# Five shared-expert tiles ahead of the routed jobs and three behind them, slot numbers ahead of expert numbers

## The diff under test

Group 0 now has three tiles, group 1 two, group 2 three, so that five tiles run before the routed jobs and three behind. The buffers of the gated products are laid out anew to hold the wider last group. In the slot computation the three operations that find each job's expert move behind the slot numbers into a function of their own, `ways`, which runs after one more gating. The down product's bank now alternates from the fifth tile on, and VectorE's order at the end is six additions of gathered tiles, one shared tile, two gathered tiles, two shared tiles.

```diff
-BASE_FIRST = 6
+BASE_FIRST = 5
-GROUPS = ((0, 4), (4, 6), (6, 8))
+GROUPS = ((0, 3), (3, 5), (5, 8))
...
-    later_aT = aT[:, :, :, :].rearrange("p a k c -> p (a k c)").rearrange("p (k n) -> p k n", k=FT)
+    later_aT = aT[:, :, :, :].rearrange("p a k c -> p (a k c)")
+    spare_act = av[:, :, :].rearrange("p a n -> p (a n)")
     def base_aT(u, k):
-        return first_aT[:, k, :] if u == 0 else later_aT[:, (k + 3 * (u - 1)) % FT, :]
+        if u == 0:
+            return first_aT[:, k, :]
+        if u == 1:
+            return later_aT[:, k * 2 * P:(k + 1) * 2 * P]
+        wide = 3 * P
+        if k < 4:
+            at = (k + 2) % 4 * wide
+            return later_aT[:, at:at + wide]
+        return spare_act[:, (k - 4) * wide:(k - 3) * wide]
...
             if job == 1:
-                pe.wait_ge(f_slots, 1)
+                pe.wait_ge(f_slots, 2)
...
-                last = mm(dn[par][:, 0:HID], aT[0:rows, par, k, :], wdn[0:rows, e, k, :], start=k == 0, stop=k == FT - 1)
+                last = mm(dn[(par + BASE_FIRST) % 2][:, 0:HID], aT[0:rows, par, k, :], wdn[0:rows, e, k, :], start=k == 0, stop=k == FT - 1)
...
-            link(v.tensor_tensor(grid[:, :, :], ends.rearrange("p (a e) -> p a e", a=1).to_broadcast([P, SLOT_TILES, EXPERTS]),
-                                 tile_no.rearrange("p (m a) -> p m a", a=1).to_broadcast([P, SLOT_TILES, EXPERTS]), ALU.is_le))
-            link(v.tensor_reduce(out=expf[:, :], in_=grid[:, :, :], axis=mybir.AxisListType.X, op=ALU.add))
-            link(v.tensor_scalar(expi[:, :], expf[:, :], float(EXPERTS - 1), None, ALU.min))
...
+        def ways():
+
+            link(v.tensor_tensor(grid[:, :, :], ends.rearrange("p (a e) -> p a e", a=1).to_broadcast([P, SLOT_TILES, EXPERTS]),
+                                 tile_no.rearrange("p (m a) -> p m a", a=1).to_broadcast([P, SLOT_TILES, EXPERTS]), ALU.is_le))
+            link(v.tensor_reduce(out=expf[:, :], in_=grid[:, :, :], axis=mybir.AxisListType.X, op=ALU.add))
+            v.tensor_scalar(expi[:, :], expf[:, :], float(EXPERTS - 1), None, ALU.min).then_inc(f_slots, 1)
...
         place()
-        for b in range(3, FT):
+        base_gated(0, 3)
+        ways()
+        for b in range(4, FT):
             base_gated(0, b)
...
-        for k in range(BACK_EARLY // 2):
+        for k in range(6):
             add_back(k)
         add_base(JOBS + BASE_FIRST, BASE_FIRST)
-        for k in range(BACK_EARLY // 2, BACK_EARLY):
+        for k in range(6, BACK_EARLY):
             add_back(k)
-        add_base(JOBS + BASE_FIRST + 1, BASE_FIRST + 1)
+        for n in range(BASE_FIRST + 1, TT_N):
+            add_base(JOBS + n, n)
```

More of the change, by code:

```diff
@@ L1788, in tensor_program @@
         block(1, 1)
-        for n in range(4):
+        for n in range(*GROUPS[0]):
             base_down(0, n)
@@ L1798, in tensor_program @@
         products(0)
-        base_down(1, 4)
-        base_down(1, 5)
+        for n in range(*GROUPS[1]):
+            base_down(1, n)
         products(1)
@@ L2071, in keep_routed @@
             dve.wait_ge(y_out[par], 16 * use + 1)
-            v.tensor_copy(yb[par][:, :], dn[par][:, 0:HID]).then_inc(f_y, 1)
+            v.tensor_copy(yb[par][:, :], dn[(par + BASE_FIRST) % 2][:, 0:HID]).then_inc(f_y, 1)
             dve.wait_ge(f_y, m + 1)
@@ L2101, in vector_program @@
         gated(0, 0, (0,))
-        add_base(4, 4)
-        add_base(5, 5)
+        for n in range(*GROUPS[1]):
+            add_base(n, n)
         gated(0, 0, (1,))
```

## The computation

```python
x = x + _L0_ffn_ref(_layernorm(x, axis=-1), ...)

def _L0_ffn_ref(x, gate_w, base_gate_up, base_down, expert_gate_up, expert_down):
    ...
    base_y = _silu_mul_mlp(xt, base_gate_up, base_down)          # shared expert, I = 704
    rw = jax.nn.softmax(xt @ gate_w.T, axis=-1)
    top_w, top_e = jax.lax.top_k(rw, TOP_K)                      # 2 of 8
    top_w = top_w / top_w.sum(axis=-1, keepdims=True)
    combine = (jax.nn.one_hot(top_e, E) * top_w[..., None]).sum(1)
    g, u = jnp.split(jnp.einsum('th,ehi->eti', xt, expert_gate_up), 2, axis=-1)
    out = jnp.einsum('eti,eih->eth', _silu(g) * u, expert_down)
    return jnp.einsum('eth,te->th', out, combine) + base_y
```

## Baseline

| | before |
|---|---|
| median of 3 executions | 913.33 us (904.8 to 916.46) |
| profiled execution: time, span | 920.24 us, 918.5 us |
| mean granted clock of TensorE, as a share of full speed | 0.91 |
| TensorE matmul busy | 830.7 us (90%) |
| VectorE busy | 518.9 us (56%) |
| ScalarE busy | 415.4 us (45%) |
| GpSimd busy | 343.8 us (37%) |
| the chain that ended last: TensorE | 67% of the span |

### One profiled run, no edit

The page is one execution under the profiler, slowest core; times in us unless marked ns, Lnnn a source line. Parts: engine busy times, 40 slices in busy tenths (PEclk is TensorE's granted clock), DMA queues, the critical chain, the costliest instruction groups (busy, mean ns, idle before and its releaser), DMA issues.

```text
span 918.5 us, 16141 instructions
## 1 busy us (share of the span) xinstructions
PE 830.7 (90%) x5468; PEld 601.0 (65%) x5469; DVE 518.9 (56%) x1277; ACT 415.4 (45%) x907; POOL 343.8 (37%) x654
## 2 busy tenths in 40 slices
PE   4779799999999999999999896866999999999993
PEld 3344486686776876866866775753566666666672
DVE  3666448768888887888888873564511111111114
ACT  2658756556665656656666362113212222222220
POOL 1146358358367465654672581003330000000005
PEclk9889879779989899799799796896999999999997
DMA  7613242141140141031211211009554100110104
GB/s 187 149 30 86 47 123 56 24 103 25 24 127 13 29 111 22 27 104 25 39 38 25 52 41 29 2 24 376 208 205 164 35 31 26 34 33 24 34 23 132
DMA packets 107618, 66.30 MB, mean 72 GB/s; under 512 B 65120, under 2 KB 98976, under 8 KB 107552
## 3 DMA queue, kind: packets, MB, share of 16 engines
q1 hardware_dynamic: 100160, 59.52, 24.0%
q0 software_dynamic: 1536, 4.20, 1.5%
q10 hardware_dynamic: 5856, 1.73, 0.8%
HBM read 50.84 MB, written 14.58 MB: 71 GB/s over the span
## 4 chain that ended last, share of the span: by engine, by line
PE 67%; ACT 4%; POOL 3%; DVE 3%; DMA 3%; issue 2%; SPq 0%; ACTq 0%; DVEq 0%
PE bank L1693 12%; PE bank L637 8%; PE bank L1772 7%; PE bank L683 5%; PE bank L1710 4%; PE bank L794 3%; PE bank L745 3%; PE bank L760 3%; PE bank L721 2%; PE bank L719 2%; PE bank L759 2%; PE bank L1732 2%; PE bank L645 2%; PE bank L764 2%; PE bank L1763 2%
## 5 line engine op out<-in xcount | busy, mean ns | idle before, releaser
L1133 DVE SCALAR_TENSOR_TENSOR y<-bank,cwh,y 128x510 f32<-128x510 f32 (+2 forms) x240 | 177.1, 743 | 48.5 <-ACT y L887 44.4
L637 PE MATMUL bank<-xnT,wbuf 128*128 128x512 f32 x320 | 159.0, 621 | 6.2 <-DVE y L1133 6.2
L1693 PE MATMUL bank<-f_wgu,f_xgT 128*128 x368 | 118.7, 466 | 0.0
L1441 POOL TENSOR_TENSOR term<-inv,blk 128x126 f32<-128x126 f32 (+22 forms) x248 | 87.4, 352 | 47.1 <-DMA blk<-a_blocks 28.3
L2147 POOL DMA_INDIRECT f_back<-slots_y,f_slot x16 | 15.4, 960 | 222.1 <-DMA slots_y<-f_yb 217.0
L1444 POOL TENSOR_TENSOR inv<-inv,term 128x126 f32<-128x126 f32 (+22 forms) x248 | 91.1, 367 | 19.4
L637 PEld LDWEIGHTS bank<-xnT,wbuf 128*128 128x128 f32 x320 | 56.5, 195 | 63.2 <-issue 50.7
L1693 PEld LDWEIGHTS bank<-f_wgu,f_xgT 128*128 128x128 f32 x368 | 66.3, 190 | 37.2 <-issue 7.7
L2049 DVE TENSOR_TENSOR f_act<-f_sg,bank 128x352 f32<-128x352 f32 x46 | 24.0, 521 | 109.5 <-PE bank L1693 109.5
L1857 ACT ACTIVATE f_sg<-bank 128x352 f32<-128x352 f32 x46 | 21.3, 463 | 123.9 <-PE bank L1693 123.9
L887 ACT ACTIVATE y<-bank,cwh 128x512 f32<-128x512 f32 x80 | 54.9, 686 | 36.1 <-PE bank L637 33.8
(11 more groups left out here) (222 smaller groups left out, 1570.5 us busy)
## 6 DMA issues: line engine op xcount, KB each, us to landing
f_wgu<-in_exp_gu SPq DMA_DIRECT2D x8, 1408.0 KB, 9.3
f_wdn<-in_exp_dn SPq DMA_DIRECT2D x8, 640.0 KB, 10.5
dr<-sums SPq DMA_DIRECT2D x16, 256.0 KB, 4.5
ex<-sums SPq DMA_DIRECT2D x16, 256.0 KB, 4.4
blk<-a_blocks SPq DMA_DIRECT2D x32, 128.0 KB, 2.7
slots_x<-oT SPq DMA_DIRECT2D x24, 128.0 KB, 1.9
f_xg<-slots_x SPq DMA_DIRECT2D x24, 128.0 KB, 2.0
slots_y<-f_yb SPq DMA_DIRECT2D x23, 128.0 KB, 1.7
```

Source lines behind the costliest of these rows:

```text
L637: last = mm(bankA[p % 2][:, :], wbuf[A.par][:, kt, wblk, :], xnT[:, kt, (p % 2) * 512:(p % 2 + 1) * 512], start=kt == 0, stop=kt == 1)
L1133: v.scalar_tensor_tensor(out=y[p % 2][:, :, k:], in0=src[:, :, 0:SEQ - k], scalar=cwh[A.par][:, cb, 3 - k:4 - k], in1=y[p % 2][:, :, k:], ...
L1441: g.tensor_tensor(step_term, inv[:, 0:r, j:j + 1].to_broadcast([P, r, k]), blk[:, j:j + 1, j + 1:].to_broadcast([P, r, k]), ALU.mult).then ...
L1693: last = mm(gu[c][:, 0:FFH], xgT[par][:, k, :], wgu[:, e, k, at:at + FFH], start=k == 0, stop=k == 1)
```

## Timing with the edit

Run time went up by 0.9%.

The kernel after took 920.56 us (median of 10 executions, 917.05 to 926.05), the kernel before 913.33 us beside it (median of 10, 904.8 to 918.41). The ratio is 1.009, 95% interval 1.0059 to 1.0121: slower by 5.4 to 11 us, 7 us in the medians. That is outside the predicted range, on the side of the rival given there (917).

A forecast was written before the change was run, and what follows sets the result against it. Two chains of small steps were taken to set the time: slots, scatters and fetch before the first expert job, gathers and additions at the end. -4.1 + 4.5 = +0.4 us, giving 913.5 us, range 906 to 919.

The forecast's parts named there:

- the rival given there: Front: VectorE's own chain hides the narrower blocks' gain, front wins only 1.0 us, end loses 4.9; 917 us, no separate chance.
- 4.1 us won in front: Before the first expert job: scatters and fetch move 4.1 us forward, from narrower blocks (3.1) and moved expert-number operations (1.0).
- 4.5 lost at the end: At the end: six wider blocks move VectorE's last gating 4.9 us, the fifth gather and the end about 4.5 later.
- a wait that the gather already had: At the end: the fifth gather's half microsecond of waiting makes it move about 4.5 us when the last gating moves 4.9.
- the work that precedes the slots comes about 3.1 us earlier: In front: three blocks narrowed from 512 to 384 columns bring the work ahead of the slots about 3.1 us earlier.
- the first block: First group, ahead of the router's logits: narrowed from 512 to 384 columns, its 6.39 us give back about 1.6.
- the second block: First group: at about 5.4 us, narrowing gives 1.3 us, of which VectorE's own work hides a part.
- The 1.0 us for the slot numbers: In front: the three operations for the expert numbers leave the chain to the scatters, which saves 1.0 us.
- half of TensorE's saved work turns into waiting for the fetch: Before the first expert job: TensorE drops nearly 9 us of work, but half of it becomes waiting for the fetch.

## Review

### Why the prediction was wrong

The kernel became 7 us slower (920.56 against 913.33; 5.4 to 11 by the interval). I had forecast 913.5, two amounts that cancel: 4.1 us won in front, 4.5 lost at the end.

**The main cause is the third shared-expert tile at the end. There the mechanism of the prediction held, and its size was a little low.** The stretch from the start of the last shared-expert group's first block to the end of the kernel grew from 34.78 to 39.93 us, +5.15. It had been put at +4.5, through the fifth of the gathers that bring back the routed results: it needs VectorE's first addition, which stands behind VectorE's last gating (the product that completes a block). Counted from the block, that gating moved by 4.8 us and the gather by 4.9. The prediction took half a microsecond off for a wait that the gather already had (0.85 us). That wait was no slack: with two tiles at the end, two other traces put the same 0.84 and 0.85 us down to that same addition. With only two tiles behind the jobs, the eighth tile's shared expert left out, and everything else as in the changed kernel, the stretch was 34.78 us again and the kernel took 915.83 us, 1.4 over the 914.42 of the kernel before beside it. With the first four additions moved between the gatings it was 37.95 us, not back near 34.78: a second chain, from the third tile's down product through its addition to the thirteenth gather, stands close behind the first, and the prediction did not have it.

**The step that failed is the gain in front, above all "the work that precedes the slots comes about 3.1 us earlier".** It took the narrower blocks at three quarters of their old time and all else as unchanged. But the first block gave back 0.9 us and not 1.6, and the router's 32 products, which follow it, became longer. With the new groups alone the first scatter of token rows into the slots, which waits for that work, came 0.4 us later than before (45.79 against 45.42 us from the start of attention's last products). The router's products took 6.15 us there and 5.54 to 6.15 in the five traces with a narrow first block, against 3.74 and 3.76 in the two with the old groups, as the granted clock fell to 0.50 within them and not at their end. In the four of these traces with more than 6 us, the second block, priced at 1.3 us of gain, took 5.40 to 5.47 us, no less than the 5.37 of before. Up to the first product of the first expert job the changed kernel won 2.5 us in its own trace, and 1.0 and 1.4 us in two others with the same front, where 4.1 were forecast.

With the first block widened back to 512 columns, and nothing else changed, the router's products took 3.78 us and the first scatter came at 42.51 us, 2.9 ahead of before. So doing more in the first block won 2.4 us against the traces with 6.1 us of router products, and 1.1 against the changed kernel's own: the narrow block paid its 0.9 us back about twice or more through the clock. What exactly the clock answers to in that short stretch these runs don't show; the width of the first block is the one thing that was changed.

The prediction had also named a rival, 917 us, in which VectorE's own chain hides what the narrower blocks give. It came nearer in the number, but not by that mechanism: with the first block at 512 columns in both and the slot numbers first in both, narrower second and third blocks brought the first scatter 1.9 us forward (42.51 against 44.39).

The Trainium skill, in "TensorE: Matmul & The Clock Gate", Part 1, says "the default state is throttled, and activity releases the throttle". The traces agree where TensorE idled: 0.50 behind the 9.5 us wait ahead of the shared expert, 1.00 later, and 0.51 over the first 4.9 us behind the 4.04 us wait, where the kernel with that wait filled had 1.00. The fall within the router's products followed no wait longer than 0.55 us since the first block began, and stays unexplained.

**The 1.0 us for the slot numbers was right.** Moved alone, they brought the first scatter 1.03 us forward; the kernel took 913.41 us beside 914.42 of the one before, too little to be told from chance.

**That half of TensorE's saved work turns into waiting for the fetch was right, but the wait was priced as free.** TensorE waited 4.04 us, because the fetch of the token tiles follows the first scatter by 21.7 to 21.8 us in all eight traces, whatever TensorE does. Behind the wait it ran at the lower clock through the first expert job's first products (3.31 us instead of 2.63). Filling the wait with idle transposes gave back 1.83 us from the first scatter to the last group's first block; from 227.63 us, no better than the 227.65 of before, to 225.80.

**What stays open.** In the traces of the two kernels the feed-forward part became 3.3 us longer (307.85 to 311.19). The changed kernel's own trace was a lucky one in front: three others with the same front reached the first scatter at 44.8 to 45.1 us instead of 43.63, so by an estimate from these 4.5 to 4.8 is the likelier loss. That is still below the 5.4 to 11 us of the interval. The attention part ahead, with the same instructions, reached its last products anywhere from 602.67 to 610.65 us in eight traces, and no run separates a part of the loss there from chance.

The range was too narrow as well: three executions of the kernel before, known when I gave it, already spread over 11.7 us, and I gave 13 around a sum of two uncertain amounts.

### What to carry to other kernels

A tile of work moved behind a loop isn't hidden because its engine is idle there: follow what the next engine puts behind it in its own order of work, here four additions behind the last gating, and with them the gathers. Price work taken away ahead of a short serial chain at the clock that the chain then gets; here 128 unused columns were worth more than they cost. Where a later start is set by a transfer, as here by the fetch, work taken from the engine that waits for it gains nothing, and may cost the clock.

### What the runs showed of the hardware

Work that is used by nothing made the work behind it faster, twice, in one trace each: 128 unused columns in the first block (router products 3.78 us instead of about 6.1), and 32 idle transposes in a wait (granted clock 1.00 instead of 0.51 behind it).

The clock fell not only in waits but while TensorE was at work: within the router's products (8 columns each) behind a block of 384 columns, and as they ended behind one of 512.

Without a change to its instructions, attention's length varied by 8 us over eight traces, and the executions of the kernel before by 14 us beside the changed one (904.8 to 918.41) and by 20 beside the first runs, the shorter ones at the higher mean granted clock (898.96 us at 0.934, 906.51 at 0.921, 919.1 at 0.909). So a loss of 5 us is read from a stretch of the trace and not from one total.
